# Regrouping the PSUM banks of the feed-forward pieces, and moving pieces, row masks and maxima in the attention steps of a two-branch transformer layer

## The chip, the core and the metric

The kernel runs on one core of a Trainium2 chip. The metric is device time in microseconds (us), from the start of the program to its end, on that core. TensorE (PE in the profile) multiplies matrices into PSUM, an accumulator memory of eight banks, each 128 partitions by 512 32-bit numbers. VectorE (DVE) and ScalarE (ACT) read PSUM. GpSimd (POOL) works on SBUF, and SyncE (SP) issues most of the DMA transfers. Each engine has its own list of instructions and works through it in order; semaphores make one wait for another.

## The reference

The input is normalized and goes through two independent branches whose results are added to it. Cut to what matters here:

```python
xn = layernorm(x)                          # 4 x 512 tokens, 512 features
# branch 1, mixing and channel feed-forward
xc  = ln(ln(x2)); kc = square(relu(shift(xc) @ Wck))   # 512 -> 2048
out1 = x2 + sigmoid(xc @ Wcr) * (kc @ Wcv)             # 2048 -> 512
# branch 2, causal attention (16 heads of 32 features), then 8 experts, top 2
attn = softmax(where(causal, q @ k.T / sqrt(32), -inf))
y = xn + (attn @ v) @ Wo.T
out2 = y + moe(rmsnorm(y))
return x + out1 + out2
```

Matmuls that need full precision are made of three passes with operands split in a high and a low half (`mm3`, lines 53 to 55).

## The kernel before, in words

The program has three stages. The first makes branch 1 up to `xc` and the projections q, k and v. The second, `heads_experts_phase`, is the one that changes. In it TensorE works on two things in turn: the 64 attention heads (4 batches of 16), and the feed-forward of branch 1 with the output projection Wo. The third stage is the experts.

The feed-forward and the projection are cut into 144 pieces, in the list `order`. A piece is 12 matmuls of 128x512 into one bank. An **up** piece is a slice of 128 hidden features for one batch. ScalarE takes its relu (`begin`, line 1912), VectorE multiplies that with the bank again to get the square (`hd_a`, line 2060), ScalarE makes the high half (`finish`, line 1933) and VectorE the low half (`finish`, line 2099). A **down** piece sums four hidden slices for 128 tokens, and VectorE adds it to `hd_acc` (lines 2068 and 2072), at the fourth chunk with one more multiplication (line 2077). A **proj** piece is the projection of 128 tokens. Down and proj together are called sums. Four ups of a chunk are followed by its four downs; four proj pieces are put in per batch. In the first batch VectorE and ScalarE also split a weight slice beside nearly every piece (line 2053 for the low half). After some pieces TensorE turns finished rows (`turn_rows`, line 2339) or multiplies them with the router's weights (`token_logits`, line 2352).

The stage is a list of 71 steps, then a tail of 35 pieces with no attention. Step s makes the scores of head s (`scores`, line 2248, three parts of 512, 384+128 and 256 columns, into two alternating banks) and the transposed scores of head i = s - 5 (`turned`, line 2260, in the same way). VectorE adds the mask to the scores and takes row maxima (`maxima`, line 2120). `scores` part n waits until `maxima` is through with part n - 2. Every four heads (a set) TensorE turns the maxima (`turn_maxima`, line 2270), ScalarE copies them (`max_row`, line 1994) and a DMA puts them beside q, where `turned` needs them. ScalarE takes the exponentials (`exps`, line 1963). In every step with i even, from 2 to 64, so at odd s, TensorE multiplies two heads' probabilities with v (`pair_output`, line 2283, 8 matmul pairs); ScalarE inverts the sums of that result in the same step (lines 1971 and 1974), and VectorE multiplies with them in the next one (line 2133), ahead of its first piece.

How many pieces a step takes is set by `pieces_before(s)`. Before the change: two in steps 0 to 4, then one and two in turn, so that two stand in the steps without `pair_output` and one in those with it; from step 64 on two and one in turn. TensorE's order in a step is: `scores` parts 0 and 1, `turned` parts 0 and 1, `turn_maxima` (in steps 4, 8, ...), the first piece, `scores` part 2, `turned` part 2, `pair_output`, the second piece. A piece's bank is `psum[5 + k % 2]`, and piece k waits until piece k - 2 has been taken.

Of the kernel before, what the change touches and what calls it, by code (L numbers as in the profile page):

```python
# [1424 lines left out]
def heads_experts_phase(nc, psum, ident, causal, routing, first_tile, route, streams, buffers, d):  # L1425
# [29 lines left out]
    def pieces_before(s):  # L1455

        early = 2 * min(s, LAG)
        middle = 3 * min(max(s - LAG, 0), N - LAG) // 2
        late = (3 * max(s - N, 0) + 1) // 2
        return early + middle + late  # L1460
# [90 lines left out]
    with ExitStack() as ctx:  # L1551
# [117 lines left out]
        def piece_bank(k):  # L1669
            return psum[5 + k % 2]  # L1670

        def taken(k):
            return (a_full, ups_before[k] + 1) if order[k][0] == "up" else (sum_taken, sums_before[k] + 1)
# [216 lines left out]
        def _(act):  # L1890
# [16 lines left out]
            def begin(k):  # L1907
                kind, b, c, m = order[k]
                if kind == "up":
                    n = ups_before[k]  # L1910
                    act.wait_ge(up_done, n + 1)
                    act.activation(relu[:, m, :], piece_bank(k)[:, :], ACT.Relu).then_inc(relu_ready, 1)
# [91 lines left out]
            for s in range(STEPS):  # L2004
# [40 lines left out]
        def _(dve):  # L2045
# [9 lines left out]
            def begin(k):  # L2055
                kind, b, c, m = order[k]
                if kind == "up":
                    n = ups_before[k]
                    dve.wait_ge(relu_ready, n + 1)
                    dve.scalar_tensor_tensor(a[:, m, :], piece_bank(k)[:, :], 0.0, relu[:, m, :],  # L2060
# [4 lines left out]
                if kind == "down" and c == 0:  # L2065
                    if b:
                        dve.wait_ge(added, 16 * adds_before[order.index(("down", b - 1, CHUNKS - 1, DEEP - 1)) + 1])
                    dve.tensor_copy(acc[:, m, :], piece_bank(k)[:, :]).then_inc(sum_taken, 1)
                elif kind == "down":
                    before = sums_before[order.index(("down", b, c - 1, m))]  # L2070
                    dve.wait_ge(sum_taken, before + 1)
                    dve.tensor_tensor(acc[:, m, :], piece_bank(k)[:, :], acc[:, m, :], ALU.add).then_inc(sum_taken, 1)
# [5 lines left out]
                elif kind == "proj":  # L2078
                    if m == 0:
                        dve.wait_ge(xn_in, b * 16 + 16)  # L2080
                    dve.tensor_tensor(xp[:, m, :], piece_bank(k)[:, :], xp[:, m, :], ALU.add).then_inc(sum_taken, 1)
# [102 lines left out]
            for s in range(STEPS):  # L2184
# [54 lines left out]
        def _(pe):  # L2239
# [12 lines left out]
            def turned(i, part):  # L2252
                n = 3 * i + part
                if part == 0 and i % SET == 0:
                    pe.wait_ge(max_in, 16 * (i // SET + 1))
                if n >= 2:
# [16 lines left out]
            def pair_output(p):  # L2273
                if p == 0:
                    pe.wait_ge(consts_ready, CONSTS)
                else:
# [11 lines left out]
            def up_piece(k, b, c, m):  # L2288
# [6 lines left out]
                if k >= 2:  # L2295
                    pe.wait_ge(*taken(k - 2))
                for q in range(HC):
                    last = mm3(pe, piece_bank(k)[:, :], up_hi[:, m, q, :], up_lo[:, m, q, :], x_hi[:, q, 1:S + 1],
# [3 lines left out]
            def total(k, left_hi, left_lo, j, ready):  # L2302
                if k >= 2:
# [688 lines left out]
```

## Time and profile before

| what | value |
|---|---|
| median of three runs | 1735.95 us (1729.69 to 1736.44) |
| the profiled execution, its own time | 1736.44 us |
| its span | 1734.7 us |
| TensorE busy | 1623.8 us (94%) |
| VectorE busy | 1021.1 us (59%) |
| ScalarE busy | 916.6 us (53%) |
| mean granted TensorE clock | 0.981 |
| second stage | about 378 to 1046 us of the span |

The profiled execution took 1.7 us more than its span and 0.5 us more than the median. A busy TensorE is not one at its peak, since matmuls overlap: a new matmul of 512 columns starts every 0.23 us while its own record is 0.40 us long. So time is best read from starts.

### The profile page before, as it was taken

Reading aid. Unit: us, or ns where it says so; the run is one execution under the profiler, and the core shown is the slowest. Engines: PE = TensorE matmul, PEld = TensorE weight load, DVE = VectorE, ACT = ScalarE, POOL = GpSimd, SP = SyncE. Lnnn points to the kernel's source line nnn. Section 1 sums busy time; section 2 is a strip of 40 time slices with the busy share of each in tenths; the row PEclk is TensorE's granted clock in tenths of the full one; section 3 lists DMA queues with packets and bytes.
Section 4 is the critical chain, followed back from the end, with each engine's and each line's share of the span. In section 5 each row is a group of like instructions: output and inputs, shape, how many; then the busy total and the mean of one; then the engine's idle time right before and its main releaser. Section 6 shows DMA issues by size and latency. Waiting matters only on the chain.

```text
span 1734.7 us, 26111 instructions
## 1 busy us (share of the span) xinstructions
PE 1623.8 (94%) x9014; PEld 1354.0 (78%) x9014; DVE 1021.1 (59%) x1980; ACT 916.6 (53%) x1649; POOL 482.7 (28%) x647
## 2 busy tenths in 40 slices
PE   3978899999989999999999899999999999999996
PEld 2756677877767777777768789898989898989895
DVE  6787743236665565565454655757565757575652
ACT  6465654334554655555643235656565656565652
POOL 4353420100211212211221312334342424252432
PEclk9989999999999999999999999999999999999998
DMA  6354576789897775984576565858585867676762
GB/s 233 107 166 153 206 221 174 231 257 317 244 284 188 208 209 141 267 234 125 160 228 213 211 192 192 284 199 270 199 276 200 271 220 251 236 242 227 246 229 25
DMA packets 119219, 370.12 MB, mean 213 GB/s; under 512 B 30175, under 2 KB 30175, under 8 KB 105378
## 3 DMA queue, kind: packets, MB, share of 16 engines
q1 hardware_dynamic: 98850, 329.36, 57.1%
q0 software_dynamic: 15696, 31.21, 9.8%
q10 hardware_dynamic: 4592, 8.52, 1.3%
q8 instruction: 45, 0.74, 0.2%
q14 instruction: 36, 0.29, 0.1%
HBM read 289.47 MB, written 85.72 MB: 216 GB/s over the span
## 4 chain that ended last, share of the span: by engine, by line
PE 66%; DVE 4%; DMA 3%; ACT 2%; issue 2%; SPq 1%; POOL 0%; DVEq 0%; ACTq 0%; POOLq 0%
PE bank L53 18%; PE bank L54 18%; PE bank L55 18%; PE bank L2283 4%; PE bank L2260 2%; PE bank L2248 2%; DMA st_qk<-hd_max_rows 1%; DVE ex_w_lo L2689 1%; PE bank L2792 1%; DMA st_qk<-scratch_qk 1%; DVE hd_a L2060 1%; DVE hd_down L2053 1%; PE bank L2352 1%; DMA scratch_rows_in<-hd_rows 1%; ACT ex_w_hi L2599 0%
## 5 line engine op out<-in xcount | busy, mean ns | idle before, releaser
L2689 DVE TENSOR_TENSOR ex_w_lo<-ex_stage,ex_w_hi 128x1024 fp32r<-128x1024 f32 x207 | 248.7, 1235 | 171.8 <-ACT ex_w_hi L2599 166.6
L2525 POOL TENSOR_TENSOR ex_a_lo<-ex_a,ex_a_hi 128x256 fp32r<-128x256 f32 x128 | 92.5, 745 | 293.2 <-ACT ex_a_hi L2621 293.1
L53 PE MATMUL bank<-ex_x_hi_a,ex_w_hi 128*128 128x256 f32 x512 | 144.8, 283 | 0.6 <-DVE ex_a L2727 0.6
L53 PE MATMUL bank<-ex_x_hi_b,ex_w_hi 128*128 128x256 f32 x512 | 144.6, 282 | 0.0
L55 PE MATMUL bank<-ex_x_hi_b,ex_w_lo 128*128 128x256 f32 x512 | 144.1, 281 | 0.0
L55 PE MATMUL bank<-ex_x_hi_a,ex_w_lo 128*128 128x256 f32 x512 | 144.1, 281 | 0.0
L54 PE MATMUL bank<-ex_x_lo_a,ex_w_hi 128*128 128x256 f32 x512 | 144.1, 281 | 0.0
L54 PE MATMUL bank<-ex_x_lo_b,ex_w_hi 128*128 128x256 f32 x512 | 144.0, 281 | 0.0
L2596 ACT ACTIVATE ex_w_hi<-ex_stage 128x1024 fp32r<-128x1024 f32 x134 | 133.8, 1048 | 1.2 <-DMA ex_stage<-in_w_moe 1.2
L2120 DVE CUSTOM_DVE_ANT_0 hd_masked<-bank,causal 128x512 bf16<-128x512 f32 (+3 forms) x256 | 114.6, 484 | 28.1 <-PE bank L2248 27.6
L53 PE MATMUL bank<-ex_w_hi,ex_a_hi 128*128 128x512 f32 x312 | 126.1, 404 | 0.3 <-DVE ex_w_lo L2689 0.3
L54 PE MATMUL bank<-ex_w_lo,ex_a_hi 128*128 128x512 f32 x312 | 123.8, 397 | 0.0
L55 PE MATMUL bank<-ex_w_hi,ex_a_lo 128*128 128x512 f32 x312 | 122.9, 394 | 0.0
L2621 ACT ACTIVATE ex_a_hi<-ex_a 128x256 fp32r<-128x256 f32 x128 | 46.7, 410 | 130.2 <-PE bank L55 129.9
L2689 DVE TENSOR_TENSOR ex_w_lo<-first_w,ex_w_hi 128x1024 fp32r<-128x1024 f32 x69 | 83.4, 1234 | 50.7 <-ACT ex_w_hi L2599 50.7
L53 PE MATMUL bank<-hd_down,hd_a_hi 128*128 128x512 f32 x256 | 105.6, 412 | 6.0 <-DVE hd_a_lo L2099 6.0
L2616 ACT ACTIVATE ex_gate<-bank 128x256 f32<-128x256 f32 x128 | 48.4, 378 | 117.4 <-PE bank L55 117.4
L53 PE MATMUL bank<-st_x_hi,hd_up 128*128 128x512 f32 x256 | 103.4, 404 | 0.5 <-DVE hd_up L2053 0.5
L54 PE MATMUL bank<-hd_down,hd_a_hi 128*128 128x512 f32 x256 | 103.8, 406 | 0.0
L55 PE MATMUL bank<-hd_down,hd_a_lo 128*128 128x512 f32 x256 | 103.4, 404 | 0.0
L54 PE MATMUL bank<-st_x_lo,hd_up 128*128 128x512 f32 x256 | 102.8, 401 | 0.0
L55 PE MATMUL bank<-st_x_hi,hd_up 128*128 128x512 f32 x256 | 102.6, 401 | 0.0
(313 smaller groups left out, 4511.7 us busy)
## 6 DMA issues: line engine op xcount, KB each, us to landing
ex_stage<-in_w_moe SPq DMA_DIRECT2D x69, 1536.0 KB, 7.2
first_w<-in_w_moe SPq DMA_DIRECT2D x23, 1536.0 KB, 6.6
hd_up<-scratch_up_halves SPq DMA_DIRECT2D x48, 512.0 KB, 6.6
hd_down<-scratch_down_halves SPq DMA_DIRECT2D x48, 512.0 KB, 6.0
st_qk<-scratch_qk SPq DMA_DIRECT2D x64, 256.0 KB, 4.8
st_qk<-scratch_qk SPq DMA_DIRECT2D x128, 64.0 KB, 4.7
scratch_up_halves<-hd_up SPq DMA_DIRECT2D x16, 512.0 KB, 4.0
scratch_down_halves<-hd_down SPq DMA_DIRECT2D x16, 512.0 KB, 5.1
```

The costliest lines, as they stand in the source:

```text
L53: pe.matmul(out, lhsT=w_hi, rhs=x_hi, start=first, stop=False)
L54: pe.matmul(out, lhsT=w_hi, rhs=x_lo, start=False, stop=False)
L55: return pe.matmul(out, lhsT=w_lo, rhs=x_hi, start=False, stop=last)
L2120: i = dve.tensor_tensor_reduce(masked[:, n % 2, cols], S_BANK[n % 2][:, cols], causal[:, S - (j + 1) * P:S], 1.0, 3.0 * NEG, ALU.add, ALU.max,
L2248: last = pe.matmul(bank[:, col:col + (j + 1) * P], lhsT=q2[0:STACK, g % SLOTS, j * P:(j + 1) * P], rhs=k2[0:STACK, g % SLOTS, 0:(j + 1) * ...
L2260: last = pe.matmul(bank[:, col:col + (TT - kt) * P], lhsT=k2[0:STACK + 1, i % SLOTS, kt * P:(kt + 1) * P], rhs=q2[0:STACK + 1, i % SLOTS, ...
L2283: last = pe.matmul(o_bank[place * PAIR:(place + 1) * PAIR, kt * P:S], lhsT=v_ones[:, p % V_SLOTS, kt, place, :], rhs=probs(2 * p + place)[ ...
L2525: pool.tensor_tensor(a_lo[:, chunk.par, m, :], a[:, m, :], a_hi[:, chunk.par, m, :].bitcast(F32), ALU.subtract).then_inc(wide_lo_ready, 1)
L2596: act.activation(w_hi[:, chunk.par, part], stage[chunk.c][:, part], ACT.Copy).then_inc(wu_hi_ready, 1)
L2616: act.activation(gate[:, m, :], up_bank[m][:, 0:TILE], ACT.Silu).then_inc(gate_ready, 1)
L2621: act.activation(a_hi[:, chunk.par, m, :], a[:, m, :], ACT.Copy).then_inc(wide_hi_ready, 1)
L2689: return dve.tensor_tensor(dst, src, hi.bitcast(F32), ALU.subtract)
```

## The change

Three things are changed, all in the second stage. In this section up, down, proj, step and set are as above.

First, `pieces_before`: 85 pieces are spread evenly over the 59 steps 5 to 63 (before: 88 in a pattern of one and two), and two stand in each step from 64 to 70. The total stays 109. With i = s - 5, step s takes floor(85(i+1)/59) - floor(85i/59) pieces. Because the place of the proj pieces follows from it, those of batches 0 and 2 now begin at piece 35 and 82 (before 41 and 89).

Second, the banks go by kind. Ups have bank 5 and sums bank 6; only in steps 0 to 5 and in the tail has each kind a second bank. An up waits for the last up to be taken, a sum for the last sum.

Third, the order inside a step. ScalarE and VectorE finish the first piece at once, ahead of `exps` part 2 and `maxima` part 2. TensorE has `pair_output` ahead of `turned` part 2, and `turn_maxima` and `max_row` come at the end of steps 3, 7, ..., one place earlier than before.

```diff
     def pieces_before(s):
         early = 2 * min(s, LAG)
-        middle = 3 * min(max(s - LAG, 0), N - LAG) // 2
-        late = (3 * max(s - N, 0) + 1) // 2
+        middle = 85 * min(max(s - LAG, 0), N - LAG) // (N - LAG)
+        late = 2 * max(s - N, 0)
...
-        def piece_bank(k):
-            return psum[5 + k % 2]
-
-        def taken(k):
-            return (a_full, ups_before[k] + 1) if order[k][0] == "up" else (sum_taken, sums_before[k] + 1)
+        TWO_UPS, TWO_SUMS = pieces_before(LAG + 1), pieces_before(LAG)
+
+        def up_bank(k):
+            return psum[4] if (k >= TAIL or k < TWO_UPS) and ups_before[k] % 2 else psum[5]
+
+        def sum_bank(k):
+            if k < TWO_SUMS:
+                return psum[2] if sums_before[k] % 2 else psum[6]
+            return psum[0] if k >= TAIL and sums_before[k] % 2 != sums_before[PIECES - 1] % 2 else psum[6]
...
# ScalarE, the step
-                if s % SET == 0 and 0 < s <= N:
-                    max_row(s // SET - 1)
                 for k in ks[:1]:
                     begin(k)
+                    finish(k)
                 if 0 <= i < N:
                     exps(i, 2)
-                for k in ks[:1]:
-                    finish(k)
...
                 for k in ks[1:]:
                     begin(k)
                     finish(k)
+                if s % SET == SET - 1 and s < N:
+                    max_row(s // SET)
...
# VectorE, the step
                 for k in ks[:1]:
                     begin(k)
+                    finish(k)
                 if s < N:
                     maxima(s, 2)
-                for k in ks[:1]:
-                    finish(k)
...
# TensorE, an up piece
-                if k >= 2:
-                    pe.wait_ge(*taken(k - 2))
+                n = ups_before[k] - (k > TAIL + TT or 0 < ups_before[k] and k < TWO_UPS)
+                if k >= TAIL and n == ups_before[TAIL]:
+                    pe.wait_ge(o_ready, N)
+                if n:
+                    pe.wait_ge(a_full, n)
...
# TensorE, a sum
-                if k >= 2:
-                    pe.wait_ge(*taken(k - 2))
+                n = sums_before[k] - (k > TAIL or 0 < sums_before[k] and k < TWO_SUMS)
+                if k == TAIL:
+                    pe.wait_ge(max_step, 3 * N)
+                if n:
+                    pe.wait_ge(sum_taken, n)
...
# TensorE, the step
-                if s % SET == 0 and 0 < s <= N:
-                    turn_maxima(s // SET - 1, misc_free[0])
-                    misc_free[0] = max_rows_ready, s // SET
                 for k in ks[:1]:
                     piece(k)
                 if s < N:
                     scores(s, 2)
+                if 2 <= i <= N and i % 2 == 0:
+                    pair_output(i // 2 - 1)
                 if 0 <= i < N:
                     turned(i, 2)
-                if 2 <= i <= N and i % 2 == 0:
-                    pair_output(i // 2 - 1)
                 for k in ks[1:]:
                     piece(k)
+                if s % SET == SET - 1 and s < N:
+                    turn_maxima(s // SET, misc_free[0])
+                    misc_free[0] = max_rows_ready, s // SET + 1
```

What stands in a row now is shown at two places. The first is VectorE around the mask of `scores` part 2 (the `128x256` row) where the step has an up piece. `hd_a` is the square, `hd_a_lo` its low half. Before, here of step 33:

```order
L2120 ISA hd_masked,hd_row_max<-bank,causal 128x128
L2120 ISA hd_row_max 128x1
L2060 SCALAR_TENSOR_TENSOR hd_a<-bank,hd_relu 128x512
L2120 ISA hd_masked,hd_row_max<-bank,causal 128x256
L2120 ISA hd_row_max 128x1
L2099 TENSOR_TENSOR hd_a_lo<-hd_a,hd_a_hi 128x512
```

After, of step 30:

```order
L2136 TENSOR_TENSOR hd_o<-bank,hd_sums_rec 32x512 x2
L2063 SCALAR_TENSOR_TENSOR hd_a<-bank,hd_relu 128x512
L2102 TENSOR_TENSOR hd_a_lo<-hd_a,hd_a_hi 128x512
L2123 ISA hd_masked,hd_row_max<-bank,causal 128x256
L2123 ISA hd_row_max 128x1
```

The mask of part 2 has moved from ahead of the low half to behind it.

TensorE behind the only piece of a step, the last matmul of an up piece first. Before, step 33 and the first rows of step 34; every step with one piece behind step 5 looks so up to step 63:

```order
L55 MATMUL bank5<-st_x_hi,hd_up 128x512
L2248 MATMUL bank1<-st_qk 128x256
L2260 MATMUL bank2<-st_qk 128x256
L2283 MATMUL bank4<-hd_p_first,hd_v_ones 64x512
L2283 MATMUL bank4<-hd_p_second,hd_v_ones 64x512
...
L2248 MATMUL bank0<-st_qk 128x512
L2248 MATMUL bank1<-st_qk 128x384
```

After, step 30 and the first rows of step 31:

```order
L55 MATMUL bank5<-st_x_hi,hd_up 128x512
L2250 MATMUL bank0<-st_qk 128x256
L2264 MATMUL bank3<-st_qk 128x256
L2250 MATMUL bank1<-st_qk 128x512
L2250 MATMUL bank0<-st_qk 128x384
```

The `pair_output` rows between the piece and the next step's scores are gone from this step; `128x384` writes the bank in which `128x256` stood, so it needs that one masked.

The second place is TensorE between two ups in a row inside a step without `pair_output`. Before, step 34:

```order
L55 MATMUL bank6<-st_x_hi,hd_up 128x512
L2248 MATMUL bank0<-st_qk 128x256
L2260 MATMUL bank3<-st_qk 128x256
L53 MATMUL bank5<-st_x_hi,hd_up 128x512
```

After, step 36:

```order
L55 MATMUL bank5<-st_x_hi,hd_up 128x512
L2250 MATMUL bank0<-st_qk 128x256
L2264 MATMUL bank3<-st_qk 128x256
L53 MATMUL bank5<-st_x_hi,hd_up 128x512
```

The second up now writes the bank that the first one has just filled.

## Rows read from the trace of the kernel before

**Rows 1.** The page, busy time of TensorE: busy us, share, instructions.

```profile
PE 1623.8 (94%) x9014; PEld 1354.0 (78%) x9014; DVE 1021.1 (59%) x1980; ACT 916.6 (53%) x1649; POOL 482.7 (28%) x647
```

**Rows 2.** Windows, the second stage: window, its length, busy us by engine, granted clock.

```profile
378.00:1046.00 668.00, 637.62 (x3235) 497.25 (x3236) 391.36 (x1040) 330.06 (x669) 127.06 (x277) 0.98 0.73 216
```

**Rows 3.** Waits of TensorE, second stage: waiting line, releaser, total us, times, longest.

```profile
PE bank L2260 <- DMA st_qk<-hd_max_rows: 6.3, 5, 2.2
PE bank L53 <- DVE hd_a_lo L2099: 6.0, 6, 3.1
PE bank L2248 <- DVE hd_row_max L2120: 5.7, 6, 1.5
```

**Rows 4.** Timeline, step 5: start, us, engine, line, operation, [idle before, releaser].

```profile
417.73 0.39 PE L55 MATMUL bank<-st_x_hi,hd_up 128*128 128x512 f32 x1
...
418.16 0.60 ACT L1912 ACTIVATE hd_relu<-bank 128x512 f32<-128x512 f32 x1 [0.85 <-PE bank L55]
...
418.50 0.47 PE L2248 MATMUL bank<-st_qk 96*128 96x512 f32 x1
...
418.79 0.69 DVE L2060 SCALAR_TENSOR_TENSOR hd_a<-bank,hd_relu 128x512 f32<-128x512 f32 x1 [0.43 <-ACT hd_relu L1912]
...
419.40 0.68 DVE L2053 TENSOR_TENSOR hd_down<-st_raw,hd_down 128x512 fp32r<-128x512 f32 x1
419.51 0.63 ACT L1933 ACTIVATE hd_a_hi<-hd_a 128x512 fp32r<-128x512 f32 x1
...
419.99 0.42 DVE L2120 CUSTOM_DVE_ANT_0 hd_masked<-bank,causal 128x256 bf16<-128x256 f32 x1
...
420.34 0.69 DVE L2099 TENSOR_TENSOR hd_a_lo<-hd_a,hd_a_hi 128x512 fp32r<-128x512 f32 x1
...
420.47 0.50 PE L2248 MATMUL bank<-st_qk 96*128 96x384 f32 x2 [1.50 <-DVE hd_row_max L2120]
```

**Rows 5.** Timeline, TensorE, a pair output's first row and the next scores.

```profile
569.92 0.64 PE L2283 MATMUL bank<-hd_p_first,hd_v_ones 128*64 128x512 f32 x1
...
572.23 0.50 PE L2248 MATMUL bank<-st_qk 96*128 96x512 f32 x1
```

**Rows 6.** Timeline, TensorE, between two pieces of a step, and between two steps.

```profile
562.73 0.28 PE L2248 MATMUL bank<-st_qk 96*128 96x256 f32 x1
...
562.97 0.40 PE L53 MATMUL bank<-hd_down,hd_a_hi 128*128 128x512 f32 x1
...
565.77 0.64 PE L2248 MATMUL bank<-st_qk 96*128 96x512 f32 x3
566.25 0.73 PE L2260 MATMUL bank<-st_qk 97*128 97x512 f32 x3
566.82 0.40 PE L53 MATMUL bank<-st_x_hi,hd_up 128*128 128x512 f32 x1
```

**Rows 7.** Timeline, behind pieces: router logits; turned rows, a sum taken, next scores.

```profile
594.90 0.95 PE L2352 MATMUL bank<-hd_wr,hd_xT 128*128 128x8 f32 x8
...
610.55 0.60 PE L2339 MATMUL bank<-ident,hd_rows 128*128 128x128 f32 x4
610.75 0.69 DVE L2072 TENSOR_TENSOR hd_acc<-bank,hd_acc 128x512 f32<-128x512 f32 x1 [1.17 <-PE bank L55]
...
610.91 0.72 PE L2248 MATMUL bank<-st_qk 96*128 96x512 f32 x3
```

**Rows 8.** Timeline, the second longest of the waits for the maxima's DMA.

```profile
536.51 0.78 PE L2260 MATMUL bank<-st_qk 97*128 97x512 f32 x3 [1.55 <-DMA st_qk<-hd_max_rows]
```

**Rows 9.** Windows around waits; the granted clock is the number behind POOL's.

```profile
420.00:425.00 5.00, 4.53 (x14) 3.74 (x15) 2.32 (x10) 1.23 (x3) 0.93 (x3) 0.66 0.99 340
520.00:525.00 5.00, 5.00 (x16) 3.73 (x16) 2.21 (x8) 0.52 (x2) 0.93 (x2) 0.60 0.70 179
535.00:540.00 5.00, 3.49 (x11) 2.88 (x12) 3.28 (x9) 1.84 (x4) 0.70 (x2) 0.76 1.06 265
770.00:780.00 10.00, 8.82 (x42) 7.16 (x41) 6.11 (x16) 6.57 (x13) 2.01 (x5) 1.00 0.99 268
```

More of the change, by code:

```diff
@@ L1911, in begin @@
                     act.wait_ge(up_done, n + 1)
-                    act.activation(relu[:, m, :], piece_bank(k)[:, :], ACT.Relu).then_inc(relu_ready, 1)
+                    act.activation(relu[:, m, :], up_bank(k)[:, :], ACT.Relu).then_inc(relu_ready, 1)
                 for w in fresh[k]:
@@ L2059, in begin @@
                     dve.wait_ge(relu_ready, n + 1)
-                    dve.scalar_tensor_tensor(a[:, m, :], piece_bank(k)[:, :], 0.0, relu[:, m, :],
+                    dve.scalar_tensor_tensor(a[:, m, :], up_bank(k)[:, :], 0.0, relu[:, m, :],
                                              ALU.max, ALU.mult).then_inc(a_full, 1)
@@ L2067, in begin @@
                         dve.wait_ge(added, 16 * adds_before[order.index(("down", b - 1, CHUNKS - 1, DEEP - 1)) + 1])
-                    dve.tensor_copy(acc[:, m, :], piece_bank(k)[:, :]).then_inc(sum_taken, 1)
+                    dve.tensor_copy(acc[:, m, :], sum_bank(k)[:, :]).then_inc(sum_taken, 1)
                 elif kind == "down":
@@ L2071, in begin @@
                     dve.wait_ge(sum_taken, before + 1)
-                    dve.tensor_tensor(acc[:, m, :], piece_bank(k)[:, :], acc[:, m, :], ALU.add).then_inc(sum_taken, 1)
+                    dve.tensor_tensor(acc[:, m, :], sum_bank(k)[:, :], acc[:, m, :], ALU.add).then_inc(sum_taken, 1)
                     if c == CHUNKS - 1:
@@ L2080, in begin @@
                         dve.wait_ge(xn_in, b * 16 + 16)
-                    dve.tensor_tensor(xp[:, m, :], piece_bank(k)[:, :], xp[:, m, :], ALU.add).then_inc(sum_taken, 1)
+                    dve.tensor_tensor(xp[:, m, :], sum_bank(k)[:, :], xp[:, m, :], ALU.add).then_inc(sum_taken, 1)
                 for w in fresh[k]:
@@ L2255, in turned @@
                     pe.wait_ge(max_in, 16 * (i // SET + 1))
+                if n == 0:
+                    pe.wait_ge(sum_taken, sums_before[TWO_SUMS])
                 if n >= 2:
@@ L2275, in pair_output @@
                     pe.wait_ge(consts_ready, CONSTS)
+                    pe.wait_ge(a_full, ups_before[TWO_UPS])
                 else:
@@ L2294, in up_piece @@
                     pe.wait_ge(x_in, b * 32 + 32)
-                if k >= 2:
-                    pe.wait_ge(*taken(k - 2))
+                n = ups_before[k] - (k > TAIL + TT or 0 < ups_before[k] and k < TWO_UPS)
[3 more added lines that the diff above has]
+                    pe.wait_ge(a_full, n)
                 for q in range(HC):
-                    last = mm3(pe, piece_bank(k)[:, :], up_hi[:, m, q, :], up_lo[:, m, q, :], x_hi[:, q, 1:S + 1],
+                    last = mm3(pe, up_bank(k)[:, :], up_hi[:, m, q, :], up_lo[:, m, q, :], x_hi[:, q, 1:S + 1],
                                x_lo[:, q, 1:S + 1], q == 0, q == HC - 1)
@@ L2308, in total @@
                         ready(q)
-                    last = mm3(pe, piece_bank(k)[:, :], left_hi(q)[:, cols], left_lo(q)[:, cols], down_hi[:, q, :],
+                    last = mm3(pe, sum_bank(k)[:, :], left_hi(q)[:, cols], left_lo(q)[:, cols], down_hi[:, q, :],
                                down_lo[:, q, :], q == 0, q == DEEP - 1)
```

## The prediction

> **What bounds the kernel now.** I read the busy times first, then TensorE's waits in the changed stage, then the timeline around one wait of each kind. TensorE is busy for 94% of the span [rows 1], and in the second stage for 637.6 of 668 us [rows 2]. So at most 30 us can be gained there by taking waits away, while every stall put on TensorE is added to the end. Its longest waits are for the maxima's DMA, 6.3 us, and for the masks of the scores, 5.7 us [rows 3]. The first goes when the maxima are turned earlier. Nowhere in this stage is TensorE shown waiting for a piece's bank: two banks, taken in turn, give every piece the time of a whole piece.
>
> The change moves hardly any work. It alters what stands on TensorE between something it makes and the place where it must have the answer. So I price stalls: the time of the answer minus the time at which TensorE arrives, both counted from the start of a piece's last matmul. Without a stall the next instruction starts 0.23 us after that.
>
> **The answers' times.** Step 5 shows the chain of an up [rows 4]. The last matmul starts at 417.73. Relu starts at 418.16 and the square ends at 419.48, which is 1.75 after 417.73. With 0.05 for the signal the bank is free at **1.80**. In the new order the high half runs from 419.51 for 0.63, the low half from about 420.17 for 0.69, and only then comes the mask of part 2. It takes 0.48 from its start (419.99) to TensorE's next start (420.47), so the answer is there at 420.86 + 0.48 = 421.34, or **3.61**. In batch 0 a weight's low half (0.68) fits into VectorE's wait for the high half and adds nothing to that. A sum's bank is taken at 610.75 + 0.69 = 611.44, with the last matmul's start at 610.55 - 0.23 = 610.32 [rows 7]. That makes 1.12, with the signal **1.17**. The mask behind it comes at 1.12 + 0.48 = **1.60**, and a weight slice or the multiplication with the gate ahead of it adds 0.68 or 0.69.
>
> **TensorE's arrivals.** Part 2 of the scores and of `turned` together take 562.97 - 562.73 = 0.24, parts 0 and 1 of both 566.82 - 565.77 = 1.05, of `turned` alone 0.57 [rows 6]. A pair output takes 572.23 - 569.92 = 2.3 [rows 5].
>
> **Part 1, masks late in steps with one piece and no pair output.** Before, such a step was step 5 alone, since pair outputs stood in every other step with one piece. Now, by 85 pieces over 59 steps, there are 18 more, all at even s. Their ups are in steps 6, 10, 22, 30, 40, 44, 58 and 62, their sums in steps 8, 12, 24, 26, 28, 38, 42, 46, 56 and 60. TensorE arrives at the next step's scores part 1 after 0.23 + 0.24 + 0.24 = 0.71 by back-to-back starts, and in step 5 at 418.74, which is 1.01 [rows 4]. I take step 5's own. An up costs 3.61 - 1.01 = 2.6, and eight cost 20.8. In step 5, 1.73 was lost already (420.47 - 418.74), so it adds 0.9. A sum costs 1.60 - 0.71 = 0.9, and ten cost 9.0; steps 8 and 12 have a weight slice (+1.4), step 46 a gate (+0.7). Behind four of the 18 pieces (steps 28, 46, 58, 62) stand logits of 0.95 and in steps 26 and 60 turned rows of 0.36 [rows 7], which cover 3.8 + 0.7. Sum: 20.8 + 0.9 + 9.0 + 2.1 - 4.5 = **28.3**.
>
> **Part 2, one piece with a pair output.** TensorE arrives after 0.71 + 2.3 + 0.2 = 3.2, against 3.61 for an up: 0.4 in each of the steps 17, 21 and 49. In steps 15, 31 and 35 `turn_maxima` asks for the mask 0.24 sooner: 0.65 each. Sums are in time. **3.2**.
>
> **Part 3, one bank.** Two ups in one step without pair output (steps 16, 36, 50, 54) cost 1.80 - 0.47 = 1.33 each, two sums (14, 18, 32, 52) 1.17 - 0.47 = 0.70 each: 8.1. With a pair output between them nothing. From the second piece of a step to the first of the next, two ups wait 1.80 - 1.28 = 0.52 (steps 9, 16, 20, 29, 34, 48) and about 0.2 at step 43: 3.3. From step 63 on there are no scores to cover: ups behind steps 63, 66 and 67 wait 0.65, 1.0 and 1.0, sums behind 65, 68 and 69 wait 0.37, 0.94 and 0.94: 4.9. Sum **16.3**. No row shows a second piece that waits for its bank. The bounds are nothing, if the wait falls together with another, and the full 1.57 that the chain is longer than 0.23 for each of 8 pairs and 13 crossings, 33 us. I take the differences, since both ends of each come from rows.
>
> **Part 4, what is saved.** Turning the maxima at the end of steps 3, 7, ... gives the DMA most of a step more, and the longest wait shown in this kind is 2.2 us [rows 3]. All 6.3 go. Two waits of 0.6 for low halves inside the steps go, since the low half is no longer behind the mask, and of the 3.3 us of mask waits behind step 5 perhaps half: together **9.1**. The tail's second banks save nothing, since no bank wait is shown there. `pair_output` ahead of `turned` part 2 moves 0.12 us: nothing, covered by the next step's 1.05. Two waits are added once each (bank 2 and bank 4 change owner), for pieces taken a step before: nothing. SP and POOL have the same lists but for steps moved by one; their work lies far ahead of its use.
>
> **Part 5, the clock.** Behind the 1.50 us wait of step 5 the granted clock of the next 5 us is 0.66; behind a longer wait it is 0.60 in 520 to 525; and in the 5 us with the 1.55 us wait it is 0.76 [rows 4, 8, 9]. The two levels are 1.2 and 2.4 GHz, so 0.66 is two thirds of 5 us at the low one, which costs 5 x 0.34 = 1.7 us. A wait of 1.18 at 777.6 was followed by none of it (770 to 780 at 1.00) [rows 9]. The eight new stalls of 2.6 are of the first kind, about twenty of 0.4 to 1.4 of the second. Six times 1.7 is 10.2, and the smaller ones may pay about as much again as the vanished waits give back. I take **10**. The ends are 0 and every one of 28 at 1.7, 48.
>
> The Trainium skill, "TensorE: Matmul & The Clock Gate", Part 1, says that the throttled state is the default and that activity releases it. By that rule a kernel with its stalls spread over 60 steps is more exposed than one with a few, and the trace agrees as far as it goes: the low clock stands behind waits.
>
> VectorE's mask of part 2 started at 419.99 although its scores had been ready at about 418.3; square and weight slice stood ahead of it [rows 4]. The Trainium skill, "PSUM — Partial Sum Buffer", section "Engine vs sequencer instructions", has it that the queues of ScalarE, VectorE and GpSimdE are strictly first in, first out. By that rule the low half now ahead of the mask costs its full chain; were the mask able to pass, parts 1 and 2 would fall to little above nothing and the sum would be some 30 us lower.
>
> **The sum.** 28.3 + 3.2 + 16.3 = 47.8 added, 9.1 saved, 10 for the clock: 48.7 us. The profiled execution took 1736.4, so 1785. That execution is 0.5 above the median, which is inside the half per cent (8.7 us) that a measurement of this kernel can tell from no change.
>
> **Rivals.**
> *Faster.* The stalls hardly show, because in one step they absorb each other and the long steps of two pieces and a pair output (9.3 us) let VectorE run ahead. Then the 9.1 saved and the clock behind those waits (about 3.4 for two) stand: 1724. For it: VectorE is busy for 391 of 668 us [rows 2]. Against: the mask chain is latency and not load, and begins only when the piece ends. It decides where the stalls together are under 4 us, a twelfth of my sum.
> *No change.* Stalls of 5 to 18 us against 9 saved: 1728 to 1745. It needs both part 1 and part 3 wrong by more than half.
> *Part 1 at half.* The stall on the mask gives VectorE and ScalarE time, so that the bank waits of part 3 next to it vanish (-8), and the mask waits are 1.3: 1736.4 + 48.7 - 8 - 13 = 1764, and without the clock's 10 1754.
> *The clock goes down with nearly every stall.* 38.7 + 48 = 87: 1823. For it: three of the waits shown of 1.5 us or more had it. Against: a stretch that is at the low level already can't fall again.
> *The change doesn't do what it says.* The transfer of the maxima would have to be late still; it costs 6 us more, inside the range.
>
> **How the numbers follow.** The forecast, 1762 to 1812, has 0.66. The half case, 1745 to 1762, has 0.13, the clock case 0.08, no change 0.05, faster 0.08. So slower by over half a per cent has 0.87, same 0.05, faster 0.08. The range runs from 1750 to 1815, leaving out the faster and unchanged cases and about half of the clock's.
>
> **What would show it.** Part 1 is right if TensorE's waits at the scores' line for `hd_row_max` grow from 5.7 to about 30 us, in some 18 places, the ups' about 2.3 us each as the profile counts idle time. Part 3 is right if waits of a piece's first matmul for `hd_a`, `hd_acc` and `hd_xp` appear, 21 in number. Part 4 is right if the waits for `hd_max_rows` are gone. Part 5 shows in the stage's clock, 0.98 now, at 0.965. The stage's length should go from 668 to about 717 us. The forecast is wrong if it stays below 685, and the reason is wrong if the stage grows while the masks' waits don't.

## The result and the profile after

| | before | after |
|---|---|---|
| median | 1732.82 us (1729.17 to 1736.44, 4 runs) | 1803.84 us (1801.71 to 1810.70, 4 runs) |
| ratio | | 1.0417, 95% interval [1.0376, 1.0458] |
| profiled execution | 1736.44 us | 1798.41 us |
| its span, granted clock | 1734.7 us, 0.981 | 1796.7 us, 0.975 |

The change makes the kernel 4.2% slower. The profiled executions differ by 62.0 us and the medians by 71.0, since the profiled execution of after is the shortest that was taken of it and that of before the longest. The forecast was 1785.

The page of after, busy times, answers to [rows 1]:

```profile
PE 1644.6 (92%) x9014; PEld 1359.1 (76%) x9014; DVE 1023.6 (57%) x1980; ACT 919.6 (51%) x1649; POOL 484.0 (27%) x647
```

The same 9014 matmuls are busy for 20.8 us more, VectorE and ScalarE for 2.5 and 3.0 us more. So it isn't new work that makes the kernel longer. The second stage of after, windows (window, length, busy us of TensorE, its weight loads, VectorE, ScalarE and GpSimd, granted clock, DMA share, GB/s), answers to [rows 2]:

```profile
376.70:1108.00 731.30, 658.70 (x3238) 503.50 (x3239) 392.78 (x1040) 332.73 (x669) 127.71 (x277) 0.96 0.66 198
```

With nearly as many matmuls (3238 against 3235) the stage takes 731.3 us in place of 668.0. That is 63.3 us, all of the difference. TensorE's idle time in it goes from 30.4 (668.00 - 637.62) to 72.6 us, 42.2 more, and its busy time from 637.6 to 658.7, 21.1 more. Over the span, the clock takes 12 of these: (1 - 0.975) x 1796.7 = 44.9 us are lost to it, before (1 - 0.981) x 1734.7 = 33.0. The other 9 are most likely starts behind a wait. Without a wait a record of 0.40 us is followed by the next start after 0.23, so 0.17 of it is overlap, and a wait takes that away. The record behind a wait is longer and the next start comes later (0.47 and 0.32 us at 506.36). So I estimate that a stall costs some 0.25 us more than it shows as idle, and the stage has 37 waits more than before (62 against 25).

TensorE's waits in the stage (waiting line, releaser, total us, times, longest), to be read against [rows 3]:

```profile
PE bank L2250 <- DVE hd_row_max L2123: 39.0, 26, 4.4
PE bank L53 <- DVE hd_a L2063: 9.5, 11, 1.3
PE bank L53 <- DVE hd_a_lo L2102: 5.8, 5, 3.1
PE bank L2274 <- DVE hd_row_max L2123: 5.2, 5, 3.3
PE bank L53 <- DVE hd_acc L2075: 3.7, 7, 0.8
...
PE bank L53 <- DVE hd_down L2056: 2.2, 1, 2.2
...
PE bank L2274 <- ACT hd_xT L1929: 1.3, 1, 1.3
PE bank L2274 <- DVE hd_logits L2092: 1.1, 2, 0.8
...
PE bank L53 <- DVE hd_acc L2071: 0.4, 1, 0.4
```

Line 2250 is the scores, 2274 `turn_maxima` and 53 a piece. The masks' waits grew from 5.7 to 44.2 us. The bank waits of line 53 for `hd_a` and `hd_acc`, which did not exist before, come to 13.6 us. The waits for `hd_max_rows` are gone. The two longest waits for a mask, in the timeline of after (start, us, engine, line, operation, [idle before, releaser]), first behind the up piece of step 40:

```profile
703.08 0.39 PE L55 MATMUL bank<-st_x_hi,hd_up 128*128 128x512 f32 x1
...
704.00 2.18 ACT L1909 ACTIVATE hd_down<-st_raw 128x512 fp32r<-128x512 f32 x4
704.13 0.69 DVE L2063 SCALAR_TENSOR_TENSOR hd_a<-bank,hd_relu 128x512 f32<-128x512 f32 x1 [1.52 <-ACT hd_relu L1916]
704.74 2.49 DVE L2056 TENSOR_TENSOR hd_down<-st_raw,hd_down 128x512 fp32r<-128x512 f32 x4
...
706.08 0.62 ACT L1937 ACTIVATE hd_a_hi<-hd_a 128x512 fp32r<-128x512 f32 x1
...
707.15 0.78 DVE L2102 TENSOR_TENSOR hd_a_lo<-hd_a,hd_a_hi 128x512 fp32r<-128x512 f32 x1
...
707.85 0.41 DVE L2123 CUSTOM_DVE_ANT_0 hd_masked<-bank,causal 128x256 bf16<-128x256 f32 x1
...
708.32 0.80 PE L2250 MATMUL bank<-st_qk 96*128 96x384 f32 x2 [4.38 <-DVE hd_row_max L2123]
```

The four weight slices of the next projection belong to this one piece. Their low halves take VectorE 2.49 us and their high halves ScalarE 2.18. They stand ahead of the piece's own halves, and the mask stands behind all of them. Then behind the up piece of step 62:

```profile
890.71 0.69 DVE L2102 TENSOR_TENSOR hd_a_lo<-hd_a,hd_a_hi 128x512 fp32r<-128x512 f32 x1 [0.62 <-ACT hd_a_hi L1937]
...
891.32 0.18 DVE L2161 TENSOR_REDUCE hd_top<-hd_logits 128x4 f32<-128x32 f32 x1
...
893.78 0.17 DVE L2173 TENSOR_TENSOR hd_gap<-hd_top 128x4 f32<-128x4 f32 x1
893.98 0.42 DVE L2123 CUSTOM_DVE_ANT_0 hd_masked<-bank,causal 128x256 bf16<-128x256 f32 x1
...
894.47 0.80 PE L2250 MATMUL bank<-st_qk 96*128 96x384 f32 x2 [4.44 <-DVE hd_row_max L2123]
```

Between the low half and the mask stand the first 12 instructions of the router's choice (`choose`, called from `finish`), 0.22 us from one start to the next, 893.98 - 891.32 = 2.66 us together.

### The profile page after: what moved, and what is told of

Read it like the earlier page. It is cut to its first block, busy times and chain, and to the rows that moved or that the text cites. A ratio compares the mean times of both kernels' runs of the same rounds, so it can differ in the third digit from the quotient of the medians.

```text
span 1796.7 us, 26112 instructions
## 1 busy us (share of the span) xinstructions
PE 1644.6 (92%) x9014; PEld 1359.1 (76%) x9014; DVE 1023.6 (57%) x1980; ACT 919.6 (51%) x1649; POOL 484.0 (27%) x647
## 4 chain that ended last, share of the span: by engine, by line
PE 63%; DVE 6%; ACT 3%; issue 3%; DMA 2%; SPq 1%; POOL 0%; DVEq 0%; ACTq 0%; POOLq 0%
PE bank L53 18%; PE bank L54 18%; PE bank L55 18%; PE bank L2288 3%; PE bank L2264 2%; PE bank L2250 2%; DVE hd_a L2063 1%; DVE ex_w_lo L2700 1%; ACT hd_relu L1916 1%; PE bank L2803 1%; ACT hd_a_hi L1937 1%; DVE hd_masked L2123 1%; DMA hd_gate<-scratch_rc 1%; DVE hd_a_lo L2102 1%; DMA hd_down<-scratch_down_halves 1%
## 5 line engine op out<-in xcount | busy, mean ns | idle before, releaser
L53 PE MATMUL bank<-st_x_hi,hd_up 128*128 128x512 f32 x256 | 106.7, 417 | 9.5 <-DVE hd_a L2063 9.5
L53 PE MATMUL bank<-hd_down,hd_a_hi 128*128 128x512 f32 x256 | 103.8, 406 | 10.8 <-DVE hd_a_lo L2102 5.8
L2632 ACT ACTIVATE ex_a_hi<-ex_a 128x256 fp32r<-128x256 f32 x128 | 46.7, 410 | 130.1 <-PE bank L55 129.9
L1967 ACT ACTIVATE hd_p_first<-bank 128x512 f32<-128x512 f32 (+1 forms) x96 | 47.2, 525 | 126.5 <-PE bank L2264 126.5
L1838 POOL TENSOR_SCALAR_AFFINE_SELECT hd_p_first<-hd_p_first 128x128 f32<-128x128 f32 (+1 forms) x96 | 37.8, 413 | 264.8 <-ACT hd_p_first L1967 259.7
L2250 PE MATMUL bank<-st_qk 96*128 96x512 f32 (+3 forms) x256 | 70.1, 343 | 42.1 <-DVE hd_row_max L2123 39.0
L2063 DVE SCALAR_TENSOR_TENSOR hd_a<-bank,hd_relu 128x512 f32<-128x512 f32 x64 | 44.2, 691 | 112.1 <-ACT hd_relu L1916 112.0
```

The source lines that it names most:

```text
L53: pe.matmul(out, lhsT=w_hi, rhs=x_hi, start=first, stop=False)
L1967: act.activation(probs(i)[:, at:at + T_COLS[part]], T_BANK[n % 2][:, 0:T_COLS[part]], ACT.Exp, scale=QK_SCALE).then_inc(exp_ready, 1)
L2063: dve.scalar_tensor_tensor(a[:, m, :], up_bank(k)[:, :], 0.0, relu[:, m, :], ALU.max, ALU.mult).then_inc(a_full, 1)
L2250: last = pe.matmul(bank[:, col:col + (j + 1) * P], lhsT=q2[0:STACK, g % SLOTS, j * P:(j + 1) * P], rhs=k2[0:STACK, g % SLOTS, 0:(j + 1) * ...
```

## The experiments

S is the schedule, K the banks by kind, O the order of ScalarE and VectorE (`finish` ahead of `exps` and `maxima` part 2), M the earlier maxima with `pair_output` ahead of `turned` part 2. The change is S, K, O and M together. Clock loss is span x (1 - granted clock), the median over a kernel's runs. Mask waits are TensorE's waits for `hd_row_max` in the second stage of the profiled execution, in us.

| kernel | median us | ratio to before, 95% interval | clock loss | mask waits |
|---|---|---|---|---|
| before (three sets of runs) | 1729.95 to 1731.97 | 1 | 28.5 to 31.1 | 5.7 |
| the change | 1803.84 | 1.0417 [1.0376, 1.0458] | 45.0 | 44.2 |
| e1: S | 1774.63 | 1.0248 [1.0224, 1.0271] | 47.9 | 29.3 |
| e2: K | 1753.57 | 1.0117 [1.0089, 1.0144] | 28.0 | 5.2 |
| e3: O | 1742.19 | 1.0060 [1.0037, 1.0084] | 33.9 | 10.0 |
| e4: M | 1740.44 | 1.0052 [1.0032, 1.0072] | 29.6 | 5.2 |
| e5: K, O, M | 1763.36 | 1.0201 [1.0182, 1.0219] | 32.6 | 10.9 |
| e6: S, O, M | 1786.47 | 1.0336 [1.0298, 1.0373] | 46.4 | 47.9 |
| e7: S, K, M | 1786.78 | 1.0338 [1.0320, 1.0357] | 43.7 | 30.1 |
| e8: all, weights and choice behind | 1813.06 | 1.0481 [1.0460, 1.0502] | 58.9 | 43.3 |
| e9: all, choice behind | 1802.60 | 1.0413 [1.0397, 1.0429] | 52.2 | 40.7 |
| e10: S, K, O | 1799.58 | 1.0398 [1.0379, 1.0417] | 46.7 | 40.1 |
| e11: before, weights and choice behind | 1738.87 | 1.0055 [1.0034, 1.0076] | 30.4 | 3.4 |

### e1 to e4: one part alone

e1 has only the new schedule:

```diff
-        middle = 3 * min(max(s - LAG, 0), N - LAG) // 2
-        late = (3 * max(s - N, 0) + 1) // 2
+        middle = 85 * min(max(s - LAG, 0), N - LAG) // (N - LAG)
+        late = 2 * max(s - N, 0)
```

> The kernel before with only the new schedule (85 pieces spread over 59 steps, two per step from 64 on); banks and orders as before. Late masks theory: the 18 steps with one piece and no pair output now make TensorE wait, but the mask stands ahead of the low half, so an up costs about 1.3 us (1.7 in batch 0) and a sum 0.9, some 22 us with the four weight slices of step 40, and about 5 for the clock: 1755 to 1765. Rival, banks: the schedule alone is harmless, since two banks in turn still cover every piece, and the time stays within 5 us of before. Rival, clock: most of the loss is TensorE's clock behind stalls, the granted clock falls to about 0.97 and waits stay under 10 us.

Measured: 42.7 us above before, outside the expected range. The 22 us of waits came, but the clock was expected to cost 5. Its waits in the stage:

```profile
PE bank L2248 <- DVE hd_row_max L2120: 29.3, 29, 3.7
...
PE bank L2248 <- DMA st_qk<-scratch_qk: 4.3, 1, 4.3
PE bank L2260 <- DMA st_qk<-hd_max_rows: 3.4, 1, 3.4
```

The masks' waits grow by 23.6 us with the banks and the order as before, so the new schedule makes them, not the banks: 19 of the 29, 23.0 of the 29.3 us, stand behind step 5 and the 18 new steps with one piece and no pair output. The clock loss is 17.6 us more, which the expected range lacked; the rest of the span (span less clock loss) grows by 25.5, from 1699.4 to 1724.9.

e2 has only the banks, with the waits that belong to them:

```diff
-        def piece_bank(k):
-            return psum[5 + k % 2]
+        def piece_bank(k):
+            return up_bank(k) if order[k][0] == "up" else sum_bank(k)
```

> The kernel before with only the banks by kind. In the old schedule 7 pairs of ups and 12 of sums stand in one step without a pair output, and 9 crossings of ups behind such a step. By the stalls of the prediction (1.33, 0.70, 0.52) that is 9.3 + 8.4 + 4.7 = 22 us of new waits for hd_a, hd_acc and hd_xp, so about 1760. Rival, late masks: banks cost under 8 us on their own because the bank wait only shifts time that is lost elsewhere anyway.

Measured: 21.6 us above before, against 22 expected (the 1760 named with it lies 6.4 us above the measured 1753.57). Its waits for a bank:

```profile
PE bank L53 <- DVE hd_a L2067: 13.2, 15, 1.4
...
PE bank L53 <- DVE hd_acc L2079: 4.4, 8, 0.8
...
PE bank L53 <- DVE hd_xp L2088: 1.6, 3, 0.5
PE bank L53 <- DVE hd_acc L2075: 1.1, 2, 0.5
```

There are 28 new waits, 20.3 us, none over 1.4 us, and no more clock loss than before (28.0 against 30.3).

e3 has only `finish` moved ahead, on both engines:

```diff
                     begin(k)
+                    finish(k)
                 if s < N:
                     maxima(s, 2)
-                for k in ks[:1]:
-                    finish(k)
```

> The kernel before with only finish ahead of exps part 2 and maxima part 2 on ScalarE and VectorE. Late masks theory: in the old schedule a pair output or a second piece stands behind every first piece, so the later mask costs about 0.4 us in 13 steps with an up, less for low halves that come sooner, plus some 2 for the router's choice that now stands ahead of the mask of step 46: +3 to +8 us, no verdict at 2%. Rival, order alone is the cause: +20 us or more in any schedule, because the mask is late in every step.

Measured: 10.2 us above before, a little more than expected. The profile shows 4.3 us more for masks and nothing else of size, and the profiled execution was the shortest of its four; the clock accounts for 3.6 of the medians' difference. Where the rest went isn't shown.

e4 has only the maxima one place earlier, and `pair_output` ahead of `turned` part 2:

```diff
-                if s % SET == 0 and 0 < s <= N:
-                    turn_maxima(s // SET - 1, misc_free[0])
+                if s % SET == SET - 1 and s < N:
+                    turn_maxima(s // SET, misc_free[0])
```

> The kernel before with only turn_maxima and max_row at the end of steps 3, 7, ... and pair_output ahead of turned part 2. The 6.3 us of waits for the maxima's DMA go, with about 3 us of low clock behind them, and turn_maxima waits little since a pair output stands ahead of it: 1722 to 1727, faster by 6 to 10 us. Rival: turn_maxima in its new place waits for the mask of part 2 in each of 16 steps, at 0.3 to 0.6 us, and what is saved is given back: within 3 us of before.

Measured: 8.5 us slower, outside what either theory expects (a gain of 6 to 10, or within 3 us). Its timeline from the end of step 15 shows a cause:

```profile
488.83 0.60 PE L2270 MATMUL bank<-ident,hd_row_max 128*4 128x128 f32 x4
...
489.96 1.21 ACT L1971 ACTIVATE hd_sums_rec<-bank 32x512 f32<-32x512 f32 x2
...
491.20 0.63 ACT L1974 ACTIVATE hd_sums_rec<-hd_sums_rec 64x512 f32<-64x512 f32 x1
...
491.86 0.59 ACT L1994 ACTIVATE hd_max_rows<-bank 4x512 fp32r<-4x512 f32 x1
...
492.47 0.58 ACTq L1999 DMA_DIRECT2D st_qk<-hd_max_rows  x1
...
493.15 1.09 ACT L1963 ACTIVATE hd_p_second<-bank 128x512 f32<-128x512 f32 x2 [0.71 <-ACT hd_max_rows L1994]
...
493.81 0.39 PE L2260 MATMUL bank<-st_qk 97*128 97x256 f32 x1 [0.44 <-ACT hd_p_second L1963]
...
498.32 0.79 PE L2260 MATMUL bank<-st_qk 97*128 97x512 f32 x3 [0.87 <-DMA st_qk<-hd_max_rows]
```

TensorE turns the maxima earlier, but ScalarE's copy stands behind `exps` part 2 and the inverse sums and is made 3 us later. The transfer then still needs 5.85 us (492.47 to 498.32) and is late by 0.87. The exponentials wait behind the copy, and TensorE behind them: such waits, for `hd_p_second`, are new and sum to 4.4 us in nine places, while 4.1 of the 6.3 us for `hd_max_rows` remain. With 2.5 us of other new waits, of `turn_rows` behind the copy above all, and 3.1 saved in all, the waits account for about 4 of the 8.5 us as idle time; the rest isn't shown.

### e5 to e7 and e10: the change without one part

e5 leaves out S, so the two lines of e1's diff stand as before.

> The changed kernel with the old schedule put back; banks, finish order and early maxima stay. Late masks theory: the 18 uncovered steps are gone, what is left are the bank waits of the second experiment (21 us alone) and the small costs of the third (10) and fourth (8), partly under one another: 1760 to 1772, so the schedule is worth 32 to 44 us of the 71. Rival, the parts simply add up: 1732 + 21.6 + 10.2 + 8.5 = 1772 exactly. Rival, finish order is what costs in any schedule: 1785 or more.

Measured: 33.4 us above before (1729.95 here), as expected. With the schedule the ratio goes from 1.0201 to 1.0417; the schedule is worth 0.0216 x 1730 = 37 us of the change. The mask waits fall to 10.9 us and the clock loss to 32.6.

e6 leaves out K, banks and waits:

```diff
-            return up_bank(k) if order[k][0] == "up" else sum_bank(k)
+            return psum[5 + k % 2]
```

> The changed kernel with piece k again in bank 5 + k % 2 and waiting for piece k - 2. Stall sum: the 16 us of bank waits go (13.6 us in the trace's idle times for hd_a and hd_acc), some of it taken up by masks that are then late in their place: 1788 to 1794. Rival, banks cost as much here as alone: 1804 - 21.6 = 1782.

Measured: 1786.47 us, between the two expectations. By the ratio, 1.0336, the banks are worth 0.0081 x 1730 = 14 us here, against 21.6 alone; the intervals are too wide to tell the two apart. The waits for a bank are gone but for one of 1.1 us, while the mask waits are at 47.9 us against 44.2. Most of that rise is in one place, `turn_maxima` of step 19:

```profile
531.02 0.69 DVE L2076 TENSOR_TENSOR hd_acc<-hd_acc,hd_gate 128x512 f32<-128x512 f32 x1 [6.93 <-DMA hd_gate<-scratch_rc]
...
532.11 1.01 PE L2268 MATMUL bank<-ident,hd_row_max 128*4 128x128 f32 x4 [6.01 <-DVE hd_row_max L2119]
```

In the change TensorE waits 3.28 us there, here 6.01, and in both the mask stands behind a product with a gate that a DMA brings. TensorE is there earlier without the bank waits and waits for the same transfer.

e7 leaves out O:

```diff
                     begin(k)
-                    finish(k)
                 if s < N:
                     maxima(s, 2)
+                for k in ks[:1]:
+                    finish(k)
```

> The changed kernel with only the old order of finish: low half behind the mask of part 2, high half behind exps part 2. Late masks theory: order and schedule work together. In the schedule experiment an uncovered up waited 1.2 to 1.9 us for the mask, in the changed kernel 2.3 to 2.9, and the router's choice stood ahead of the mask in steps 31 and 63: 15 to 20 us back, 1784 to 1790, against 10 us that the order costs in the old schedule. Rival, additive: 1794.

Measured: 1786.78 us, as expected; by the ratio, 1.0338, O is worth 0.0079 x 1730 = 14 us. The mask waits are 30.1 us, 14.1 less than in the change, while O alone adds 4.3 to them in the old schedule. So in the waits order and schedule work together, as the theory says. In the times, 14 against 10.2 us, the intervals don't separate them.

e10 leaves out M, so the lines of e4's diff stand as before.

> The changed kernel with turn_maxima, max_row and pair_output back in their old places (schedule, banks and finish order as changed). Alone on the kernel before, the new places cost 8.5 us (e4). Theory A: they cost as much here: 1793 to 1798. Theory B: in the new schedule the old place runs into the transfers of the maxima (e1 had 3.4 us in one wait for them and 6 us in waits for its slot), so the new places are worth nothing or a small gain: 1801 to 1810.

Measured: ratio 1.0398 against 1.0417, with intervals that overlap. Here the earlier maxima neither cost nor save anything that can be measured, and 1799.58 lies between the two theories' ranges. No wait for `hd_max_rows` is left in e10 either: the delays that the other parts put into the steps have most likely given that transfer its time.

Alone, the four parts cost 42.7 + 21.6 + 10.2 + 8.5 = 83.0 us, together 71.0, so they seem to overlap in part.

### e8, e9 and e11: work behind the mask

e8 is the change with VectorE's weight slices, the router's choice and its weights called behind `maxima` part 2:

```diff
-                for w in fresh[k]:
-                    if slices[w] in split_at:
-                        weight(split_at[slices[w]])
...
-                if k in choose_at:
-                    choose(choose_at[k])
...
                 if s < N:
                     maxima(s, 2)
+                for k in ks[:1]:
+                    rest(k)
```

> The changed kernel with one thing of the document's missed term taken away: VectorE's weight slices, the router's choice and its weighing now stand behind maxima part 2 of their step, the same instructions as before. If these long runs ahead of a mask are what the forecast lacked, the waits of 4.4 us in steps 41 and 63 fall to about 2, those of step 30 and 31 (1.6 and 3.1) by 2 in all: 7 us of waits and 3 for the clock, 1792 to 1797. Rival, the missing 22 us are the clock: nothing moves beyond 3 us.

Measured: 1813.06 us, slower than the change where 7 to 12 us less were expected. The 4.44 us wait fell to 1.77, but the 4.38 us one only to 3.87, as ScalarE's four high halves still stand ahead of `hd_a_hi`. The wait for the gate's transfer in step 19 rose from 3.28 to 5.80, and the waits for weights from 2.2 to 6.8 us. So the mask waits fell by 0.9 us only, to 43.3. The median of the span less its clock loss is the same as that of the change (1752.9 each), so the difference is in the clock, 58.9 us against 45.0.

e9 moves only the choice and its weights, and leaves the weight slices in place.

> The changed kernel with only the router's choice and weights (choose, weigh on VectorE) behind the mask of scores part 2; the weight slices stay where the change has them. e8 moved both and was 9 us slower than the change. Theory A: the harm of e8 came from the weight slices, whose low halves were then late for TensorE (6.8 us of waits for hd_down), and the choice alone gains its 2.7 us in step 62 and little elsewhere: 1799 to 1803. Theory B: any work put behind the mask makes the next square later and costs as much as it gains: 1803 to 1806. Theory C: the low clock of e8 (0.966) has to do with the choice: over 1808.

Measured: 1802.60 us, in the first theory's range, and no different from the change by the intervals. The step that it aims at did what this theory says:

```profile
896.54 0.69 DVE L2105 TENSOR_TENSOR hd_a_lo<-hd_a,hd_a_hi 128x512 fp32r<-128x512 f32 x1 [0.62 <-ACT hd_a_hi L1940]
897.15 0.42 DVE L2128 CUSTOM_DVE_ANT_0 hd_masked<-bank,causal 128x256 bf16<-128x256 f32 x1
...
897.63 0.80 PE L2259 MATMUL bank<-st_qk 96*128 96x384 f32 x2 [1.77 <-DVE hd_row_max L2128]
```

The mask follows the low half at once and the wait is 1.77 in place of 4.44: 2.67 us less, for 2.66 us of choice. The span less clock loss is 6.0 us shorter (1746.9), and the clock loss 7.2 us more.

e11 makes e8's edit to the kernel before.

> The kernel before, with VectorE's weight slices and the router's choice of the first piece behind the mask of scores part 2. Its mask waits of 1.50, 1.18 and 1.19 us (steps 5, 25, 57) have such work ahead of the mask. Theory A: two of the three waits go and with them some of the low clock: 1725 to 1731, and 1.0 to 3.5 us of waits for hd_row_max in place of 5.7. Theory B: the low halves of the weights come late for TensorE as in e8, new waits for hd_down of 3 us or more: 1733 to 1742.

Measured: 8.0 us slower than before, in the middle of what the second theory expects, though its line in the profile is another. The mask waits fell to 3.4 us, but the waits for which the profile names no releaser rose from 3.9 to 11.1 us over the span. The longest, 2.06 us in the kernel before:

```profile
902.96 0.69 DVE L2096 TENSOR_TENSOR hd_a_lo<-hd_a,hd_a_hi 128x512 fp32r<-128x512 f32 x1 [1.90 <-ACT hd_a_hi L1933]
903.56 1.89 DVE L2053 TENSOR_TENSOR hd_down<-st_raw,hd_down 128x512 fp32r<-128x512 f32 x3
...
904.35 0.76 PE L53 MATMUL bank<-hd_down,hd_o_hi 128*128 128x512 f32 x1 [4.65 <-issue]
```

A projection piece needs the low half of its weight slice (`hd_down`), which now is made behind the square, its low half and the mask. It starts 0.79 us after the first of the slices does. So in this kernel the weight slices belong ahead of the mask, as TensorE needs them in the next piece.

No version beat the kernel before.

## Why the prediction was right, and where it missed

**Direction and places: right.** Slower at 0.87, and the mechanism is the one forecast: TensorE idle behind chains of ScalarE and VectorE, with the engines' load unchanged. The stage grew by 63.3 us where 49 were forecast and 685 us was the bound for being wrong.

**Part 1, mis-sized; the step that failed.** The working took 28.3 us, from an up of 2.6 and a sum of 0.9, and forecast about 30 us of mask waits at the scores' line in some 18 places. They were 39.0 us in 26 places, with 5.2 more at `turn_maxima`. Four of the eight ups are nearly as sized: forecast about 2.3 as the profile counts idle time, measured 2.67, 2.87, 2.46 and 2.39 (steps 6, 10, 22 and 44). Step 5, priced at 0.9 more than before, shows 2.56 in place of 1.50 [rows 4]. What failed is the assumption that only the square, its halves and now and then a weight slice stand ahead of the mask. The other lines of `begin` and `finish` were not counted:
- step 40: four slices of the projection, 4.38 instead of 2.3;
- step 62: the router's choice, 4.44, where the logits of 0.95 were even taken off the 2.3;
- step 58: the logits' 0.95 had been taken off here too, which leaves 1.35, and the wait is 2.12. The square starts 0.2 us late, behind the product for `hd_o`, and a short instruction of `finish` (`hd_mean_sq`, 0.15) stands ahead of the mask;
- step 30: the choice of batch 1 belongs to the piece before it and holds VectorE until 623.5. Step 30's scores part 2 and the scores behind it wait 1.60 and 0.28 for masks that start late, and then come the up's own 3.06, where 2.3 was forecast:

```profile
620.65 0.18 DVE L2161 TENSOR_REDUCE hd_top<-hd_logits 128x4 f32<-128x32 f32 x1
...
623.54 0.69 DVE L2123 CUSTOM_DVE_ANT_0 hd_masked<-bank,causal 128x512 bf16<-128x512 f32 x1
...
624.29 0.39 PE L2250 MATMUL bank<-st_qk 96*128 96x256 f32 x1 [1.60 <-DVE hd_row_max L2123]
```

- steps 19, 27 and 43, where `turn_maxima` stands at the end of the step: 3.28, 1.32 and 0.79. In steps 27 and 43 it waits for its own bank, which turned rows or logits (`hd_xT`, `hd_logits`) still hold. In step 19 it waits for a mask behind a multiplication with a gate that is still on its way:

```profile
533.52 0.69 DVE L2080 TENSOR_TENSOR hd_acc<-hd_acc,hd_gate 128x512 f32<-128x512 f32 x1 [4.20 <-DMA hd_gate<-scratch_rc]
534.13 0.42 DVE L2123 CUSTOM_DVE_ANT_0 hd_masked<-bank,causal 128x256 bf16<-128x256 f32 x1
...
534.62 0.60 PE L2274 MATMUL bank<-ident,hd_row_max 128*4 128x128 f32 x4 [3.28 <-DVE hd_row_max L2123]
```

These come to 2.1 + 3.1 + 0.8 + 2.6 + 5.4 = 14.0 us over the forecast's terms. On the profiled pair the whole miss is 62.0 - 48.7 = 13.3 us. That the two are so close is partly chance, as other terms are off both ways: the clock took 1.9 us more than forecast, and a wait of 3.3 us for the transfer of `st_qk`, which the kernel before has, is gone. e9 takes away one of these places by itself, and the wait falls as it should, though the time doesn't; the others are read from the timeline.

The masks and the low half go in VectorE's order. The choice ahead of the mask costs its full length: without it, in e9, the wait is 2.67 us shorter, for 2.66 us of choice. By the rule of the Trainium skill, "PSUM — Partial Sum Buffer", section "Engine vs sequencer instructions", VectorE's queue is strictly first in, first out; these numbers agree.

**Part 2: right in kind, small.** The 0.65 forecast for `turn_maxima` in steps 15, 31 and 35 shows as 0.41, 0.94 and 0.41; behind steps 17, 21 and 49 stand 0.18, none and 0.72 for the forecast 0.4 each.

**Part 3: right.** Forecast 16.3 us in 21 waits. The profile shows 13.6 us of idle in 19. The forecast counts from start to start, which adds some 0.17 for the overlap to each wait, so about 16.8 by its own count, and by e6 the banks are worth 14 us. The first bank wait of two ups inside a step, and the crossing behind it:

```profile
506.36 0.47 PE L53 MATMUL bank<-st_x_hi,hd_up 128*128 128x512 f32 x1 [1.27 <-DVE hd_a L2063]
...
510.89 0.47 PE L53 MATMUL bank<-st_x_hi,hd_up 128*128 128x512 f32 x1 [0.47 <-DVE hd_a L2063]
```

1.33 and 0.52 were forecast, against some 1.4 and 0.6 by that count. No wait for `hd_xp` came, against the forecast.

**Part 4: right as to the wait, wrong as to what brings it.** The 6.3 us for `hd_max_rows` are gone. But e4 and e10 show that the earlier place does not remove them: alone it leaves 4.1 us of them and costs 8.5 us, and without it they are gone too. The two waits of 0.6 for low halves inside the steps are gone as forecast. Yet `hd_a_lo` has 5.8 us in five waits, before 6.0 in six [rows 3], since three others of 0.54 to 0.68 us have come behind step 63. So the total for low halves hardly falls.

**Part 5: right for the profiled pair.** Forecast 10 us, measured 11.9. By the medians over the runs it is 14.7 (45.0 - 30.3). The stage's clock is 0.96, forecast 0.965. Over the experiments it goes with the long waits and hardly with the short ones. The six kernels with the new schedule and the change lose 43.7 to 58.9 us, and TensorE waits 1.4 us or more in 13 to 16 places of their second stage. Those without it, e2 with its 28 short waits among them, lose 28.0 to 33.9 and have 4 to 8 such places. No run separates the long waits from the schedule. Nor does the loss follow the sum of the mask waits: e1 has 29.3 us of them and loses 47.9, the change 44.2 and 45.0.

**The rivals.** Faster and no change needed stalls under 18 us; the mask waits alone are 44.2. Part 1 at half fell too: the bank waits stayed. That the two sorts of wait share time, as it says, isn't shown: e6's 14 us against e2's 21.6 point that way, but most of the rise of the mask waits in e6 is the wait for one transfer. The clock's rival at 1823 did not come. The transfers of the maxima, which the last rival had late, are in time in the change.

## What to carry to other kernels

When a step's order is changed, list everything that the moved call issues in each step where it does so, the rare branches too (a router's choice, four slices in place of one, a product with something still in flight), and look at what stands ahead of the waited-for instruction there. In this kernel a buffer or a step of cover taken from TensorE cost the whole latency of the two engines' chain less the work between, and long waits came with a lower clock besides. Work that looks misplaced ahead of a mask may be what another engine needs next: try it on the old kernel first.

## What the runs showed of the hardware

The same waits came with different amounts of clock loss. The change waits 2.56 and 2.67 us near 420 and 429 us, e9 2.57 and 2.67. The windows behind them, first of the change:

```profile
420.00:430.00 10.00, 7.33 (x28) 5.93 (x29) 4.98 (x17) 4.10 (x9) 1.24 (x3) 0.83 0.53 168
430.00:440.00 10.00, 10.00 (x55) 7.14 (x54) 3.64 (x9) 4.59 (x9) 1.00 (x3) 1.00 0.53 154
```

and of e9:

```profile
420.00:430.00 10.00, 7.33 (x21) 5.81 (x21) 3.80 (x12) 3.46 (x7) 1.24 (x3) 0.67 0.39 127
430.00:440.00 10.00, 10.00 (x40) 7.14 (x40) 2.52 (x10) 2.37 (x5) 0.99 (x3) 0.69 0.54 152
```

1.7 us are lost to the clock in the one, 3.3 + 3.1 = 6.4 us in the other, with busy times of TensorE that are the same. So a gain of a few microseconds in waits can be lost again, as in e9, and the clock loss of a kernel with many long waits is known to some 10 us only: over its five runs the change loses 44.9 to 56.1 us. Which of the waits are the dear ones stays open, and with it whether e8 and e9 really lose more than the change. Their medians are higher, but the granted clocks overlap (e8 0.966 to 0.971, e9 0.969 to 0.971, the change 0.969 to 0.975).

The transfer of four rows of maxima, 8 KB, took 5.85 us in e4 from its issue to the start of TensorE that waited for it. The DMA engines' mean busy share was 1.07 and 0.91 in the windows 490 to 495 and 495 to 500 us.
